# The last group of a Mamba-2 mixer written behind its loop, with an output projection in halves

**Profile.** The page is one execution under the profiler, slowest core; times in us unless marked ns, Lnnn a source line. Parts: engine busy times, 40 slices in busy tenths (PEclk is TensorE's granted clock), DMA queues, the critical chain, the costliest instruction groups (busy, mean ns, idle before and its releaser), DMA issues.

```text
span 1670.7 us, 33688 instructions
## 1 busy us (share of the span) xinstructions
PE 1628.3 (97%) x9948; PEld 1381.6 (83%) x9948; DVE 1250.4 (75%) x2256; ACT 1012.5 (61%) x1987; POOL 810.0 (48%) x512
## 2 busy tenths in 40 slices
PE   5699999999999999999999999999999999999999
PEld 4488888888888888888888888888888888888887
DVE  4878884888758885688847887488865888578873
ACT  4467763677437773577626775377734776367751
POOL 3736760466405762166603765056730767136650
PEclk9799999999999999999999999999999999999999
DMA  6154422243303432143212443033420443123411
GB/s 187 41 150 109 119 58 47 78 123 99 83 13 102 118 93 59 32 123 100 81 47 68 122 110 83 0 108 100 115 60 22 122 110 83 47 62 104 128 43 50
DMA packets 96894, 142.04 MB, mean 85 GB/s; under 512 B 36209, under 2 KB 36337, under 8 KB 96753
## 3 DMA queue, kind: packets, MB, share of 16 engines
q1 hardware_dynamic: 96160, 141.26, 31.4%
q10 hardware_dynamic: 720, 0.62, 0.1%
HBM read 136.50 MB, written 5.34 MB: 85 GB/s over the span
## 4 chain that ended last, share of the span: by engine, by line
PE 93%; DVE 4%; DMA 1%; ACT 1%; issue 1%; SPq 0%; DVEq 0%; ACTq 0%
PE ps L848 45%; PE ps L1032 21%; PE ps L999 7%; PE ps L988 6%; PE ps L975 6%; PE ps L963 4%; DVE y_lo L807 1%; PE ps L867 1%; PE ps L1016 1%; DVE b_T L621 1%; PE ps L899 0%; DMA acc<-x_dram 0%; PE ps L858 0%; DMA pair_vectors<-ys 0%; ACT b_T L414 0%
## 5 line engine op out<-in xcount | busy, mean ns | idle before, releaser
L310 POOL TENSOR_TENSOR w_lo<-w_raw,w_hi 128x512 fp32r<-128x512 f32 x150 | 195.4, 1306 | 687.9 <-ACT w_hi L410 669.2
L848 PE MATMUL ps<-xn_hi,w_hi 128*128 128x512 f32 x1184 | 481.4, 407 | 0.0
L848 PE MATMUL ps<-xn_hi,w_lo 128*128 128x512 f32 x1184 | 463.3, 391 | 0.0
L848 PE MATMUL ps<-xn_lo,w_hi 128*128 128x512 f32 x1184 | 462.0, 390 | 0.0
L520 ACT ACTIVATE ps<-rows,vec 128x128 f32<-128x128 f32 x1024 | 308.9, 353 | 76.4 <-DVE ys L795 45.2
L848 PEld LDWEIGHTS ps<-xn_hi,w_lo 128*128 128x128 f32 x1184 | 222.6, 188 | 49.2
L848 PEld LDWEIGHTS ps<-xn_hi,w_hi 128*128 128x128 f32 x1184 | 223.5, 189 | 40.9 <-issue 1.4
L848 PEld LDWEIGHTS ps<-xn_lo,w_hi 128*128 128x128 f32 x1184 | 223.7, 189 | 40.0
L807 DVE TENSOR_TENSOR y_lo<-ys,y_hi 128x512 fp32r<-128x512 f32 x128 | 105.5, 829 | 166.9 <-ACT y_hi L560 166.9
L560 ACT ACTIVATE y_hi<-ys 128x512 fp32r<-128x512 f32 x128 | 78.9, 629 | 220.3 <-PE ps L1032 219.6
L1032 PE MATMUL ps<-wo_hi,y_hi 128*128 128x512 f32 x512 | 203.2, 397 | 5.3 <-DVE y_lo L807 5.3
(11 more groups left out here) (136 smaller groups left out, 2424.0 us busy)
## 6 DMA issues: line engine op xcount, KB each, us to landing
w_raw<-w_in_dram SPq DMA_DIRECT2D x148, 256.0 KB, 3.3
yoff<-exp_cumsum SPq DMA_DIRECT2D x128, 224.0 KB, 3.6
rows<-cumsum_rows SPq DMA_DIRECT2D x64, 256.0 KB, 3.7
wo_raw<-w_out_dram SPq DMA_DIRECT2D x64, 256.0 KB, 2.7
rows<-cumsum_rows SPq DMA_DIRECT2D x64, 192.0 KB, 3.9
rows<-cumsum_rows SPq DMA_DIRECT2D x64, 128.0 KB, 3.9
rows<-cumsum_rows SPq DMA_DIRECT2D x64, 64.0 KB, 4.1
pair_vectors<-ys SPq DMA_DIRECT2D x1, 2112.0 KB, 6.5
```

Of the source, the lines that this page charges most:

```text
L310: eng.tensor_tensor(w_lo[slot][:, :], w_raw[slot][:, :], w_hi[slot][:, :].bitcast(F32), ALU.subtract).then_inc(lo_ready[slot], 1)
L848: ins = eng.matmul(dst[:, h, :], w[slot][:, kt * P:(kt + 1) * P], a[:, kt, h * HALF:(h + 1) * HALF], start=(kt == 0 and n == 0), stop=(kt ...
```

**Timings so far.**

| | before |
|---|---|
| median of 3 runs | 1671.98 us (1671.05 to 1673.25) |
| profiled execution: time, span | 1672.45 us, 1670.7 us |
| TensorE matmuls busy | 1628.3 us, 97% |
| VectorE, ScalarE, GpSimd busy | 1250.4 us (75%), 1012.5 us (61%), 810.0 us (48%) |
| granted TensorE clock, mean | 0.995 of full speed |
| chain that ended last, TensorE's share | 93% |
| GpSimd for a pair: state part, gate, two squares, sum | 2130, 2412, 2 x 1040, 2398 ns |

**Task.**

```python
xn = layernorm(x)
zxbcdt = xn @ in_proj_w.T                       # 512 -> gate 8192, xBC 10240, dt 128
gate, xBC, dt = split(zxbcdt)
xBC = silu(causal_conv4(xBC) + conv_b)          # depthwise, 4 taps
x_, B, C = split(xBC)                           # 128 heads of 64; 8 groups, state 128
dt = softplus(dt + dt_bias); A = -exp(A_log)
y = Y_diag + Y_off + D * x_                     # Y_diag, Y_off: the chunked state-space scan over 1024 tokens
y = y * silu(gate)
yg = y.reshape(1, 1024, 8, 1024)                # 8 groups of 1024 channels
y = (yg * rsqrt(mean(yg * yg, -1) + 1e-5)).reshape(1, 1024, 8192) * norm_w
return x + y @ out_proj_w.T + ffn(xn)           # ffn: one 4-bit quantised 512 x 512 linear layer
```

**Modification.** The loop goes over 7 groups. The eighth stands behind it: its first six pairs in a loop of their own, its last two and its close unrolled, for every engine. The last group leaves out what belonged to a ninth: the conv input behind the last pair, B and C with their taps, silu, transposes and scores, and the weight loads and splits for them. Its output projection is cut into 16 units of 12 matmuls, tile by half (pairs 0 to 3 or 4 to 7): first the first halves of tiles 0 to 6, then their second halves, then both halves of tile 7. Units 0 and 1 stand in the last pair's body, units 2 to 15 in the close. Tiles accumulate in PSUM banks 0 to 5 and 7, tile 7 in bank 0 again. `y_hi` and `y_lo` of units 0 to 3 are made in the bodies of the last two pairs.

```diff
+        def last_ps(i):
+            return ps[:, (0, 1, 2, 3, 4, 5, 7, 0)[i], :]
...
+        LAST = GROUPS - 1
+        UNITS = [(i, 0) for i in range(7)] + [(i, 1) for i in range(7)] + [(7, 0), (7, 1)]
+        EARLY = 4
+        def followed(g, p, by=1):
+            return not (isinstance(g, int) and isinstance(p, int) and p + by >= PPG)
```

ScalarE (the last three lines stand at the end of `pair`):

```diff
+            def y_high_last(j):
+                i, half = UNITS[j]
+                act.wait_ge(y_gated, START + LAST * PPG + (half + 1) * 4)
+                act.wait_ge(y_used, START + LAST * HH + max(j - 1, 0))
+                act.wait_ge(y_lo_ready, START + LAST * HH + max(j - 1, 0))
+                src = ys[:, half * 4 * SEQ:(half + 1) * 4 * SEQ].rearrange("p (c t) -> p c t", c=4)[:, :, i * P:(i + 1) * P]
+                eng.activation(y_hi[j % 2][:, :, :], src, ACT.Copy).then_inc(y_hi_ready, 1)
+            def close_last():
+                for j in range(EARLY, HH):
+                    y_high_last(j)
+                    if j == 9:
+                        act.wait_ge(rs_step, LAST * 6 + 2)
+                        eng.activation(rs[:, 2, :], rs[:, 1, :], ACT.Sqrt).then_inc(rs_root, 1)
...
+                if not followed(g, p, 2):
+                    y_high_last(2 * par)
+                    y_high_last(2 * par + 1)
```

VectorE (`y_low_last` is built like `y_high_last`; in `pair` units 0 to 3 stand ahead of the addition into `ys`, which counts `res_added`):

```diff
+            def close_last():
+                def add_tile(t):
+                    dve.wait_ge(y_used, START + LAST * HH + UNITS.index((t, 1)) + 1)
+                    eng.scalar_tensor_tensor(out=acc[:, t, :], in0=last_ps(t), scalar=rs[:, 4, t:t + 1],
+                                             in1=acc[:, t, :], op0=ALU.mult, op1=ALU.add).then_inc(tile_added, 1)
+                for j in range(EARLY, HH):
+                    y_low_last(j)
+                    if j == 9:
+                        dve.wait_ge(sq_done, LAST + 1)
+                        newton(ps_y[:, 0, 0:8], EPS, 1.0 / GROUP_CH, rs_step, rs_root, LAST * 6, LAST + 1)
+                    if j >= 9:
+                        add_tile(j - 9)
+                add_tile(7)
```

TensorE (the last lines stand in `pair`):

```diff
+            def out_unit(j):
+                i, half = UNITS[j]
+                pe.wait_ge(wo_lo_ready, START + LAST * PPG + (half + 1) * 4)
+                pe.wait_ge(y_lo_ready, START + LAST * HH + j + 1)
+                for k in range(4):
+                    ws = slice((half * 4 + k) * HID, (half * 4 + k + 1) * HID)
+                    for n, (a, w) in enumerate(((y_hi, wo_hi), (y_hi, wo_lo), (y_lo, wo_hi))):
+                        ins = eng.matmul(last_ps(i), a[j % 2][:, k, :], w[:, ws],
+                                         start=(half == 0 and k == 0 and n == 0), stop=(half == 1 and k == 3 and n == 2))
+                ins.then_inc(y_used, 1)
+            def close_last():
+                done = LAST * PPG + PPG
+                pe.wait_ge(z_ready, START + done * 2)
+                out_unit(2)
+                out_unit(3)
+                pe.wait_ge(yoff_scaled, START + done)
+                out_unit(4)
+                out_unit(5)
+                pe.wait_ge(res_added, START + done + 1)
+                out_unit(6)
+                out_unit(7)
+                pe.wait_ge(sq_added, START + done)
+                for t in range(8):
+                    ins = eng.matmul(ps_y[:, 0, t:t + 1], sqs[:, t * P:(t + 1) * P], ones[:, 0:1], start=True, stop=True)
+                ins.then_inc(sq_done, 1)
+                for j in range(8, HH):
+                    if UNITS[j] == (7, 0):
+                        pe.wait_ge(tile_added, START + LAST * 8 + 1)
+                    out_unit(j)
...
                 pe.wait_ge(tile_added, START + g * 8 - 1)
-                project(ps_a, 1, slot_no(g, p), (0,))
+                if followed(g, p):
+                    project(ps_a, 1, slot_no(g, p), (0,))
+                else:
+                    out_unit(0)
                 pe.wait_ge(tile_added, START + g * 8)
-                project(ps_a, 1, slot_no(g, p), (1,))
+                if followed(g, p):
+                    project(ps_a, 1, slot_no(g, p), (1,))
+                else:
+                    out_unit(1)
```

More of the change, by code:

```diff
@@ L247, in _ @@
             sp.wait_ge(mask_step, 7)
[L248 to L272, removed]
@@ new lines, in pair @@
+            def pair(g, pp, par):
+                q = g * PPG + pp * 2 + par
+                p = pp * 2 + par
+                if followed(g, p):
+                    load_w(1, q + X0 + 1, slot_no(g, p))
+                load_w(0, q + Z0, slot_no(g, p))
+                if followed(g, p):
+                    load_cpar((1 + par) % 2, (q + 1), conv_no(g, p) - 1)
+                sp.wait_ge(res_added, START + q)
+                sp.dma_start(vec[par][:, :], vec_d[:, bass.ds(q * VEC, VEC)]).then_inc(vec_in[par], 16)
+                sp.wait_ge(e_ready, START + q * 2)
+                load_rows(q)
+                sp.wait_ge(wo_hi_ready, START + q)
+                sp.wait_ge(wo_lo_ready, START + q)
+                sp.dma_start(wo_raw[:, :], w_out[bass.ds(q * P, P), :]).then_inc(wo_in, 16)
+                sp.wait_ge(y_summed, START + q)
+                for h in range(2):
+                    sp.dma_start(yoff[h * HEAD_DIM:(h + 1) * HEAD_DIM, CH:],
+                                 ecs_d[bass.ds(q * 2 + h, 1), CH:].to_broadcast([HEAD_DIM, SEQ - CH])).then_inc(yoff_in, 16)
@@ L273, in _, with close_group @@
+            def close_group(g):
+                gn = g + 1
                 load_w(1, gn + C0, slot_no(g, PPG))
@@ L276, in _ @@
                 load_cpar(0, gn + PAIRS + GROUPS, conv_no(g, PPG))
-            load_w(1, X0, slot_no(GROUPS, 0))
-            load_w(0, Z0, slot_no(GROUPS, 0))
+            with sp.Fori(0, GROUPS - 1) as g:
+                with sp.Fori(0, PPG // 2) as pp:
+                    for par in range(2):
+                        pair(g, pp, par)
+                close_group(g)
+            with sp.Fori(0, PPG // 2 - 1) as pp:
+                for par in range(2):
+                    pair(LAST, pp, par)
+            for par in range(2):
+                pair(LAST, PPG // 2 - 1, par)
             for i in range(8):
@@ L365, in _, with pair @@
             split_lo(0, 2)
-            with pool.Fori(0, GROUPS) as g:
+            def pair(g, pp, par):
+                q = g * PPG + pp * 2 + par
+                p = pp * 2 + par
+                if followed(g, p, 2):
+                    split_lo(1, slot_no(g, p) + 1)
+                if followed(g, p):
+                    split_lo(0, slot_no(g, p) + 1)
+                y = ys[:, bass.ds(p * SEQ, SEQ)]
+                pool.wait_ge(res_added, START + q + 2)
+                y_off = ys[:, bass.ds(p * SEQ + CH, SEQ - CH)]
+                eng.tensor_tensor(y_off, y_off, yoff[:, CH:], ALU.add).then_inc(y_summed, 1)
+                pool.wait_ge(y_summed, START + q + 1)
+                pool.wait_ge(z_ready, START + q * 2 + 2)
+                eng.tensor_tensor(y, y, zs[:, :], ALU.mult).then_inc(y_gated, 1)
+                pool.wait_ge(y_gated, START + q + 1)
+                pool.wait_ge(sq_added, START + q)
+                for half in (1, 0):
+                    yh = ys[:, bass.ds(p * SEQ + half * HALF, HALF)]
+                    ins = eng.tensor_tensor(ysq[:, half * HALF:(half + 1) * HALF], yh, yh, ALU.mult)
+                ins.then_inc(y_squared, 1)
+                pool.wait_ge(y_squared, q + 1)
+                pool.wait_ge(sqs_clear, g + 1)
+                eng.tensor_tensor(sqs[:, :], sqs[:, :], ysq[:, :], ALU.add).then_inc(sq_added, 1)
@@ L368, in _, with close_group @@
+            def close_group(g):
+                split_lo(0, slot_no(g, PPG) + 1)
+                split_lo(1, slot_no(g, PPG) + 1)
+            with pool.Fori(0, GROUPS - 1) as g:
                 with pool.Fori(0, PPG // 2) as pp:
                     for par in range(2):
[L370 to L392, removed]
@@ L393, in _ @@
-                split_lo(0, slot_no(g, PPG) + 1)
-                split_lo(1, slot_no(g, PPG) + 1)
+                        pair(g, pp, par)
+                close_group(g)
+            with pool.Fori(0, PPG // 2 - 1) as pp:
+                for par in range(2):
+                    pair(LAST, pp, par)
+            for par in range(2):
+                pair(LAST, PPG // 2 - 1, par)
         @block.scalar
@@ L502, in _ @@
             act.wait_ge(ffn_added, 8)
[L503 to L550, removed]
@@ new lines, in close_last, with pair, decays, tap @@
+            def close_last():
[4 more added lines that the diff above has]
+                        eng.activation(rs[:, 2, :], rs[:, 1, :], ACT.Sqrt).then_inc(rs_root, 1)
+            def pair(g, pp, par):
+                q = g * PPG + pp * 2 + par
+                p = pp * 2 + par
+                v = vec[par]
+                cp, x_next = cpar[(1 + par) % 2], xT[(par + 1) % 2]
+                eng.activation(warm[:, :], ones[:, 0:1], ACT.Exp)
+                act.wait_ge(vec_in[par], (g * (PPG // 2) + pp + 1) * 16)
```

(227 more changed lines are left out.)

52 lines of the change are left out of this document (removed).

**Effect.** The kernel now needs 1.1% less time.

| | before | changed |
|---|---|---|
| median (range) | 1672.25 us (1671.05 to 1673.25, 4 runs) | 1652.98 us (1651.62 to 1653.70, 4 runs) |
| ratio, 95% interval | | 0.9886 (0.9873 to 0.9899) |
| profiled execution: time, span | 1672.45, 1670.7 us | 1651.62, 1649.5 us |
| granted TensorE clock, mean | 0.995 | 0.995 |
| TensorE matmuls busy | 1628.3 us, 97% | 1608.0 us, 97% |

The kernel is 19.3 us faster. The two profiled spans differ by more, 21.2 us, and 1.85 us of that is no part of the change: the projection of the first full pair in the loop begins at 115.07 us in the one and at 113.22 us in the other. In the six profiles of this study, which all run the same instructions up to there, that point lies between 112.7 and 115.6 us.

The account below looks back on a forecast made before the run. TensorE, busy for 97% of the span, was taken to bound the kernel. 1672.0 us less 19.9 us of removed work plus 2.2 us of new waits gave 1654.3 us; predicted 1654 us, between 1651 and 1658.

Parts of the forecast that it names:

- The removed work: TensorE's stream in the last group: conv projection 5.47, B and C with wait 11.8, transposes 0.87, scores 1.78; together 19.9 us.
- That the gate would be hidden: Close of the last group: five half units, about 2.7 us each, 13.7 us in all, cover GpSimd's gating of the last pair.
- What comes back: New TensorE waits in the last group: 0.5, 0.4, 1 and 0.3 us allowed, 2.2 us together.
- The wait at the first half unit: Unit 0, in the last pair, runs beside a weight split; 0.5 us allowed.
- The wait behind the last pair's matmuls: Behind the last pair's matmuls, y_lo of unit 2 is only just in time; 0.4 us allowed.
- The 1 us for y_lo beside GpSimd's gate and squares: Units 4 to 7 run beside GpSimd's work, where one y_lo had taken 2.90 us; 1 us allowed.
- The 0.3 us around the reciprocal root: Allowance of 0.3 us for new waits around the reciprocal root, part of the 2.2 us.
- The way to the other side: Two buffers hide nothing: 16 units pay 0.63 + 0.68 + about 0.2 us, 24 us; kernel 1676 us; chance of slower 0.02.

**Why the prediction was right.**

The kernel went from 1672.25 us to 1652.98 us; the forecast was 1654 us, between 1651 and 1658.

**The main cause** is that TensorE, busy for 97% of the span and nearly the whole chain of waits in the last group, no longer computes for a ninth group that doesn't exist (96 matmuls and the wait behind them, about 20 us), and that the output projection, cut into half tiles, fills the holes which that work leaves. From the first transpose of the last pair to the end it took 80.6 us before and takes 61.35 us now, 19.2 of the 19.3 us measured.

**The removal needs the halves.** With the dead work removed but whole tiles kept, the kernel took 1665.5 us: only 6.0 us of the gain. TensorE then stood 7.70 us until GpSimd had gated the last pair and y_hi and y_lo were made of it, and its next 24 matmuls ran partly at half clock, 2.1 us in all. The halves without the removal weren't run; in the kernel before, TensorE stood only 0.67 us ahead of the output projection, so they had little to fill there. With the last group merely written behind the loop and all its work kept, it took 1670.8 us against 1671.5 us, a ratio of 0.9997 (0.9987 to 1.0006): the place of the code changes nothing.

**The removed work, forecast as 19.9 us, was sized right.** It was read from the chain: 5.47 us for the conv projection, 11.8 us for C and B with the wait behind them, 0.87 us for transposes and 1.78 us for scores. The stretch shrank by 19.2 us with 0.59 + 0.25 us of new waits in it, so about 20.1 us gross. The 0.2 us above the forecast lie in how the chain's rows count: from start to start in the timeline the conv projection took 5.56 us (1590.98 to 1596.54), where its row has 5.47, and the projection of C began at 1607.16 us, where its row has 1607.23.

**That the gate would be hidden held.** It was forecast that five units of 2.7 us would cover GpSimd's gating. The gate ended at 1612.8 us, some 7 us before the unit that needs it was due.

**What comes back, forecast as 2.2 us, was over-sized: it was 0.84 us.** This is the one step that missed: the forecast gain was 17.7 us, the measured one 19.3 us, and 1.4 us of the difference is this term.

- The wait at the first half unit, forecast as 0.5 us, measured 0.59 us, for the reason given: its y_lo ran beside a GpSimd weight split and took 1.37 us in place of 0.69 us. With y_hi made ahead of that split, y_lo of the first two units took 1.29 us together in place of 1.96 us, the wait was gone and the stretch 0.57 us shorter.
- The wait behind the last pair's matmuls, forecast as 0.4 us, measured 0.25 us.
- The 1 us for y_lo beside GpSimd's gate and squares was 0. The forecast took the 2.90 us of one y_lo before as what GpSimd does to y_lo. But who starts first holds the other up: here each y_lo started just before, or shortly before the end of, a GpSimd instruction, took 0.69 to 0.79 us, and GpSimd's grew by 0.3 to 0.5 us each, off the path. This is luck of the timing and not design: with one buffer, the y_lo's come at other moments, and one took 2.43 us. Each y_lo ended only about 1 us before its unit began (at 1610.52 and 1611.58 us for the first), so one y_lo held for 2.2 us would have cost about 1.3 us, by estimate from these starts and a hand-over of 0.14 us: the allowed 1 us was a fair price for something that didn't happen.
- The 0.3 us around the reciprocal root was 0: the root's work ended at 1625.9 us and the tile addition behind it at 1626.7 us, ahead of the next y_hi at 1627.3 us.

**The way to the other side was priced about right.** It was said that without two working buffers all 16 units would pay and the kernel would take 1676 us. With one buffer for y_hi and y_lo, eleven of the sixteen units waited 1.64 us, and it took 1680.0 us. The forecast had 1.5 us for a unit; from start to start most took 1.9 us more. Beside that stand a y_lo held by GpSimd (a wait of 3.38 us), 0.6 us in the last pair, and a unit at about half clock (1.6 us), while one unit, behind the sums of squares, didn't wait.

**What to carry to other kernels.**

A loop that prepares the next iteration does dead work in its last one; on the bounding engine it costs its full length, here about 20 us, and the chain of waits gives the size. But that work may also be cover: before taking it out, look for what else waits underneath (here 7.7 us of gating and of making y_hi and y_lo) and bring other ready work forward, in pieces small enough to need only what is finished. Check then that each piece is longer than the making of its operands (2.7 us against 1.3 us and hand-overs), with a second buffer.

**What the runs showed of the hardware.**

- Behind an idle stretch of 7.70 us TensorE's clock was granted at 0.50, its 1.2 GHz level, for some 4 us, and the matmuls came every 0.43 us in place of 0.23 us; the idle stretch cost 2.1 us beyond itself. The Trainium skill, "TensorE: Matmul & The Clock Gate", section "Loop structure matters more than you think", says likewise that a long wait between matmuls (there for a DMA) drops the clock. With one buffer for y_hi and y_lo, waits of 1.6 to 3.4 us between units of 3.0 us were followed by 0.52 once, behind waits of 3.38 and 1.91 us in a row; from 1630 us to the last unit, where the waits were 1.64 us, the clock was granted in full.
- VectorE's y_lo and GpSimd's elementwise instructions held each other up in both directions. GpSimd's gate, squares and sum paid 0.3 to 0.5 us when y_lo was first; y_lo paid up to 2.2 us (2.90 against 0.69) when it was second. Which of the two it is changed with a shift of 0.1 us (y_lo 0.04 us behind the start of the sum took 2.90 us, 0.05 us ahead of it 0.69 us), so a price read from one such pair doesn't carry over to another schedule.
- From one execution to the next the start of the loop moved between 112.7 and 115.6 us with the same code before it. Two spans compare better from a common point behind the first loads: there the kernel before and its unrolled copy agree within 0.1 us.
